# A GRU, attention and experts on one core: the weights brought in during the recurrence in pieces

## The edit

Each expert's load becomes three, one per product (gate, up, down), each with a semaphore of its own, and each store becomes three as well; for this the factors of an expert lie side by side in DRAM, U with its C. The load of a piece of the next expert but one is sent when the product that reads the piece has been copied out. The shared factors are loaded in 3 pieces, the small matrices in 4 and the attention weights in 24; one of these 31 pieces goes out per expert merged, after its third product. The waits count accordingly. The arithmetic is the same.

```diff
--- before.py
+++ after.py
@@ -227,7 +227,8 @@
         consts, bias_ok = sem("constants_ready"), sem("r_bias_summed")
         sh_pe, sh_cp = sem("shared_product"), sem("shared_copied")
         pair = lambda n: [sem(f"{n}_{u}") for u in range(2)]
-        ex_ld, ex_st = pair("expert_loaded"), pair("expert_stored")
+        ex_ld = [[sem(f"expert_loaded_{u}_{n}") for n in range(3)] for u in range(2)]
+        ex_st = pair("expert_stored")
         ex_p, ex_pc = sem("expert_product"), sem("expert_copied")
         wih_ld, whh_ld = [sem(f"wih_loaded_{g}") for g in range(NG)], sem("whh_loaded")
         xt_ld = pair("x_loaded")
@@ -297,8 +298,12 @@
         NE = 4
         assert len(EX_AT) == NE * UE and UE * NT == E and len(GI_AT) == 2 * NC
         EX_W = (FF, FF, D // 2, D // 2)
-        EX_U = (0, 1, 2, 2)
-        EX_C = (3 * RANK, 3 * RANK + FF, 3 * RANK + 2 * FF, 3 * RANK + 2 * FF + D // 2)
+        EX_PIECE = (0, 1, 2, 2)
+        EX_U = (0, RANK + FF, 2 * (RANK + FF), 2 * (RANK + FF))
+        EX_C = (RANK, 2 * RANK + FF, 3 * RANK + 2 * FF, 3 * RANK + 2 * FF + D // 2)
+        IN_PIECE = (slice(0, RANK + FF), slice(RANK + FF, 2 * (RANK + FF)), slice(2 * (RANK + FF), EIN))
+        OUT_PIECE = (slice(0, FFP), slice(FFP, 2 * FFP), slice(2 * FFP, EW))
+        STORED = 3 * 16
         EX_O = (0, FFP, 2 * FFP, 2 * FFP + D // 2)
 
         def like(ap, ref):
@@ -318,35 +323,45 @@
                 sp.dma_start(whh[:, :, g * D:(g + 1) * D], a["whh"][g].rearrange("p (k n) -> p k n", k=KD)).then_inc(whh_ld, 16)
             load_x(a["x_blocks"][1], 1)
             sp.dma_start(lam[0:1, 0:32], a["lambdas"]).then_inc(lam_ld, 16)
-            one_of = lambda ap: ap.rearrange("o p m -> (o p) m")
-            ex_v = a["experts"].rearrange("(i u) p m -> u i p m", u=UE)
+            def load_expert(e, n):
+                sp.dma_start(est[:, e % UE, IN_PIECE[n]], a["experts"][e][:, IN_PIECE[n]]).then_inc(ex_ld[e % UE][n], 16)
+
             for u in range(UE):
-                sp.dma_start(est[:, u, :], a["experts"][u]).then_inc(ex_ld[u], 16)
+                for n in range(3):
+                    load_expert(u, n)
                 sp.sem_inc(ex_st[u], 16)
-            sp.dma_start(stage[:], a["stage"]).then_inc(small_loaded, 16)
-            sp.dma_start(smalls[:], a["smalls"]).then_inc(small_loaded, 16)
-            sp.dma_start(wT[:].rearrange("p k n -> p (k n)"), a["attn_w"]).then_inc(ws_ld, 16)
-            cd_v = comb_d.rearrange("(i u) p n -> u i p n", u=UE)
-
-            def pass_experts(it, more):
-
-                for u in range(UE):
-                    sp.wait_ge(ex_pc, it * (NE * UE) + (NE * (u + 1) + 2))
-                    if isinstance(it, int):
-                        sp.dma_start(cd_v[u, it], ecomb[:, u, :]).then_inc(ex_st[u], 16)
-                        if more:
-                            sp.dma_start(est[:, u, :], a["experts"][UE * (it + 1) + u]).then_inc(ex_ld[u], 16)
+
+            SM_AT, WT_AT = SMALL // 4, 6 * KD * D // 24
+            wT_flat = wT[:].rearrange("p k n -> p (k n)")
+
+            def load_late(n):
+                if n < 3:
+                    at = slice(n * STAGE // 3, (n + 1) * STAGE // 3)
+                    sp.dma_start(stage[:, at], a["stage"][:, at]).then_inc(small_loaded, 16)
+                elif n < 7:
+                    at = slice((n - 3) * SM_AT, (n - 2) * SM_AT)
+                    sp.dma_start(smalls[:, at], a["smalls"][:, at]).then_inc(small_loaded, 16)
+                elif n < 31:
+                    at = slice((n - 7) * WT_AT, (n - 6) * WT_AT)
+                    sp.dma_start(wT_flat[:, at], a["attn_w"][:, at]).then_inc(ws_ld, 16)
+
+            def pass_experts(it):
+                for q in range(NE * UE):
+                    u, n = divmod(q, NE)
+                    sp.wait_ge(ex_pc, it * (NE * UE) + (q + 3))
+                    if n == 2:
+                        load_late(it * UE + u)
                     else:
-                        sp.dma_start(one_of(cd_v[u, bass.ds(it, 1)]), ecomb[:, u, :]).then_inc(ex_st[u], 16)
-                        sp.dma_start(est[:, u, :], one_of(ex_v[u, bass.ds(it + 1, 1)])).then_inc(ex_ld[u], 16)
-
-            for it in range(NT // 2 - 1):
-                for par in range(2):
-                    sp.wait_ge(gi_pe, (it * 2 + par + 1) * NC)
-                    load_x(a["x_blocks"][it * 2 + par + 2], par)
-                    pass_experts(it * 2 + par, True)
-            for i in range(NT - 2, NT):
-                pass_experts(i, i < NT - 1)
+                        piece, e = EX_PIECE[n], UE * it + u
+                        sp.dma_start(comb_d[e][:, OUT_PIECE[piece]], ecomb[:, u, OUT_PIECE[piece]]).then_inc(ex_st[u], 16)
+                        if e + UE < E:
+                            load_expert(e + UE, piece)
+
+            for it in range(NT):
+                if it < NT - 2:
+                    sp.wait_ge(gi_pe, (it + 1) * NC)
+                    load_x(a["x_blocks"][it + 2], it % 2)
+                pass_experts(it)
             for b in range(B):
                 if b:
                     sp.wait_ge(x2_d, b * KD)
@@ -362,7 +377,7 @@
             eot_v = eot.rearrange("p (i u) -> p u i", u=CB)
             shx_r = shx_d.rearrange("b i p d -> (b i) p d")
             for u in range(UE):
-                sp.wait_ge(ex_st[u], 16 * NT + 16)
+                sp.wait_ge(ex_st[u], STORED * NT + 16)
             sp.wait_ge(tab_pe, 1)
             for u in range(CB):
                 load_weights(eot[0:1, u:u + 1], u)
@@ -535,17 +550,17 @@
                 if u in EX_AT:
                     q = EX_AT.index(u)
                     x, n = divmod(q, NE)
-                    if n == 0:
-                        pe.wait_ge(ex_ld[x], it * 16 + 16)
+                    if n < 3:
+                        pe.wait_ge(ex_ld[x][n], it * 16 + 16)
                     pe.wait_ge(ex_pc, it * (NE * UE) + (q + 1))
-                    by_columns(K[5 - q % 2][:, 0:EX_W[n]], est[:, x, EX_U[n] * RANK:(EX_U[n] + 1) * RANK], est[:, x, EX_C[n]:EX_C[n] + EX_W[n]], True, True).then_inc(ex_p, 1)
+                    by_columns(K[5 - q % 2][:, 0:EX_W[n]], est[:, x, EX_U[n]:EX_U[n] + RANK], est[:, x, EX_C[n]:EX_C[n] + EX_W[n]], True, True).then_inc(ex_p, 1)
 
             def merge_shared(u):
                 if u in MERGE_AT:
                     n = MERGE_AT.index(u)
                     f, rhs, dst_ = merges[n]
                     if n == 0:
-                        pe.wait_ge(small_loaded, 32)
+                        pe.wait_ge(small_loaded, 7 * 16)
                     else:
                         pe.wait_ge(sh_cp, n)
                     by_columns(K[7][:, 0:rhs.shape[1]], st_sU[:, f, :], rhs, True, True).then_inc(sh_pe, 1)
@@ -576,7 +591,7 @@
             steps(NT - 2, 0, True)
             steps(NT - 1, 1, False)
 
-            pe.wait_ge(ws_ld, 16)
+            pe.wait_ge(ws_ld, 24 * 16)
             pe.wait_ge(h_kept, T)
 
             def projected(b, n):
@@ -819,7 +834,7 @@
                         q = EX_AT.index(u)
                         x, n = divmod(q, NE)
                         if n == 0:
-                            act.wait_ge(ex_st[x], it * 16 + 16)
+                            act.wait_ge(ex_st[x], it * STORED + 16)
                         act.wait_ge(ex_p, it * (NE * UE) + (q + 1))
                         cp(ecomb[:, x, EX_O[n]:EX_O[n] + EX_W[n]], K[5 - q % 2][:, 0:EX_W[n]]).then_inc(ex_pc, 1)
 
@@ -836,7 +851,7 @@
             steps(NT - 2, 0, True)
             steps(NT - 1, 1, False)
             for u in range(UE):
-                act.wait_ge(ex_st[u], 16 * NT + 16)
+                act.wait_ge(ex_st[u], STORED * NT + 16)
             def keep_projection(b, n):
                 if b < B:
                     act.wait_ge(pj_pe, b * NPJ + n + 1)
@@ -1027,7 +1042,7 @@
                     steps(it * 2 + par, par)
 
             for u in range(UE):
-                dve.wait_ge(ex_st[u], 16 * NT + 16)
+                dve.wait_ge(ex_st[u], STORED * NT + 16)
             ch(v.memset(x2T[:, :, 0:3], 0.0))
 
             bc = lambda ap, *s: ap.broadcast_to([P, *s])
@@ -1268,7 +1283,7 @@
         by_k(np.concatenate([L0_ffn_s_Rg, L0_ffn_s_Ru]).T),
         by_k(padded(L0_ffn_s_Rd.T, SFP)), by_k(padded(L0_ffn_Rd.T, FFP))], axis=1)
     out["stage"] = np.concatenate([L0_ffn_s_Ug, L0_ffn_s_Uu, L0_ffn_s_Ud, L0_ffn_s_Cg.T, L0_ffn_s_Cu.T, L0_ffn_s_Cd.T], axis=1)
-    out["experts"] = np.concatenate([L0_ffn_Ug, L0_ffn_Uu, L0_ffn_Ud, turned(L0_ffn_Cg), turned(L0_ffn_Cu), turned(L0_ffn_Cd)], axis=2)
+    out["experts"] = np.concatenate([L0_ffn_Ug, turned(L0_ffn_Cg), L0_ffn_Uu, turned(L0_ffn_Cu), L0_ffn_Ud, turned(L0_ffn_Cd)], axis=2)
     return out
```

## What the kernel has to compute

```python
x = x + attn(gru(cond_2048, x, W_ih, W_hh, b_ih, b_hh), l_q1, l_k1, l_q2, l_k2, wq, wk, wv, wo)
x = x + ffn(causal_depthwise_conv(x, cond_2048[:, None, :]), gate_w, Rg, Ru, Rd, Ug, Cg, Uu, Cu, Ud, Cd, s_Rg, ...)

def cell(h, x):                       # 512 steps in sequence, batch 4, width 512
    gi = x @ W_ih + b_ih
    gh = h @ W_hh + b_hh
    r = sigmoid(i_r + h_r)
    z = sigmoid(i_z + h_z)
    n = tanh(i_n + r * h_n)
    return (1.0 - z) * n + z * h

def ffn(xf, ...):                     # 32 experts, the best 4 per token, all of low rank 128
    rg, ru = xf @ Rg.T, xf @ Ru.T
    for Ug_e, Cg_e, Uu_e, Cu_e, Ud_e, Cd_e, w_e in experts:
        g = silu(rg @ Ug_e.T @ Cg_e.T)
        u = ru @ Uu_e.T @ Cu_e.T
        rd = g * u @ Rd.T
        y = y + w_e[:, None] * (rd @ Ud_e.T @ Cd_e.T)
    g = silu(xf @ s_Rg.T @ s_Ug.T @ s_Cg.T)
    u = xf @ s_Ru.T @ s_Uu.T @ s_Cu.T
    return y + g * u @ s_Rd.T @ s_Ud.T @ s_Cd.T
```

## Baseline

| what | value |
|---|---|
| time, median of 3 runs | 3153.43 us (3152.78 to 3159.9) |
| the profiled execution: time, span | 3153.05 us, 3151.2 us |
| busy share of TensorE, VectorE, ScalarE, GpSimd | 91%, 54%, 36%, 19% |
| chain of waits: TensorE, VectorE, ScalarE, "issue" | 48%, 27%, 10%, 7% |
| Sync's DMA queue q1 | 36242 packets, 157.04 MB |
| instruction queues q8 and q14 | 467 packets, 7.65 MB; 116 packets, 0.95 MB |
| experts loaded; merged experts stored | 32 x 800 KB; 32 x 640 KB |
| attention weights; small matrices; shared factors | 6144 KB; 1664 KB; 1152 KB |

### Its profile

How to read it: one execution, slowest core, us unless ns; L and a number is a source line. 1 busy time by engine, 2 the same in 40 slices (tenths; PEclk the granted TensorE clock), 3 DMA queues, 4 the chain that set the end, 5 groups by cost and what they waited for, 6 DMA issues and landing times.

```text
span 3151.2 us, 140799 instructions
## 1 busy us (share of the span) xinstructions
PE 2856.7 (91%) x61664; PEld 2152.5 (68%) x61664; DVE 1715.1 (54%) x7258; ACT 1124.7 (36%) x5068; POOL 595.2 (19%) x2298
## 2 busy tenths in 40 slices
PE   7999999999999999999999998998989987599990
PEld 6888887888888888887887645445445454477770
DVE  4666666666666666666666616336255264622226
ACT  3343343343333333333434325133142251144430
POOL 1222222222222222222222200000000000156650
PEclk9999999999999999999999998978989978799995
DMA  5101101010010101001010000000000000388878
GB/s 231 45 23 35 37 23 45 27 45 23 27 45 23 45 27 45 24 26 45 23 42 23 34 1 1 20 14 1 34 1 21 14 1 7 111 316 317 310 248 310
DMA packets 52569, 211.81 MB, mean 67 GB/s; under 512 B 7026, under 2 KB 9106, under 8 KB 49042
## 3 DMA queue, kind: packets, MB, share of 16 engines
q1 hardware_dynamic: 36242, 157.04, 13.9%
q0 software_dynamic: 13440, 41.98, 3.8%
q10 hardware_dynamic: 2304, 4.20, 0.3%
HBM read 146.56 MB, written 56.62 MB: 64 GB/s over the span
## 4 chain that ended last, share of the span: by engine, by line
PE 48%; DVE 27%; ACT 10%; issue 7%; DMA 4%; POOL 4%; POOLq 0%; SPq 0%; DVEq 0%; ACTq 0%
PE banks L506 17%; PE banks L593 9%; DVE arena L1001 4%; ACT arena L802 3%; PE banks L755 3%; POOL arena L424 3%; ACT arena L809 3%; DVE arena L1009 3%; DVE arena L1023 3%; PE banks L624 3%; DVE arena L1005 3%; DVE arena L1012 2%; DVE arena L1016 2%; DVE arena L1010 2%; PE banks L512 2%
## 5 line engine op out<-in xcount | busy, mean ns | idle before, releaser
L506 PE MATMUL banks<-arena 128*4 128x128 f32 x49152 | 1542.1, 273 | 60.2 <-issue 18.1
L506 PEld LDWEIGHTS banks<-arena 128*4 128x4 f32 x49152 | 1228.6, 87 | 343.1 <-DVE arena L1023 179.3
L1001 DVE STREAM_TRANSPOSE arena<-banks 128x128 f32<-128x128 f32 x512 | 163.5, 319 | 405.0 <-PE banks L506 405.0
L802 ACT ACTIVATE arena<-arena 128x16 f32<-128x16 f32 x512 | 116.3, 227 | 724.2 <-DVE arena L1005 724.2
L512 PE MATMUL banks<-arena 128*32 128x128 f32 (+2 forms) x7208 | 337.2, 296 | 18.2 <-issue 10.4
L785 ACT ACTIVATE arena<-banks 128x512 f32<-128x512 f32 (+5 forms) x457 | 194.4, 431 | 299.7 <-PE banks L637 83.1
L593 PE MATMUL banks<-arena 128*128 128x512 f32 x640 | 279.6, 595 | 1.4 <-POOL arena L426 1.4
L422 POOL TENSOR_TENSOR arena<-arena 128x8 f32<-128x8 f32 x512 | 108.2, 211 | 656.5 <-ACT arena L802 633.0
L512 PEld LDWEIGHTS banks<-arena 128*32 128x32 f32 x7208 | 214.5, 111 | 21.4 <-issue 19.8
L593 PEld LDWEIGHTS banks<-arena 128*128 128x128 f32 x640 | 121.7, 191 | 152.5 <-issue 152.5
L426 POOL COPY arena<-arena 128x16 f32<-128x16 f32 x512 | 109.7, 214 | 393.7 <-DVE arena L1023 393.7
(11 more groups left out here) (187 smaller groups left out, 3646.7 us busy)
## 6 DMA issues: line engine op xcount, KB each, us to landing
arena<-comb_d SPq DMA_DIRECT2D x96, 640.0 KB, 6.8
arena<-experts_dram SPq DMA_DIRECT2D x32, 800.0 KB, 6.3
comb_d<-arena SPq DMA_DIRECT2D x32, 640.0 KB, 3.8
arena<-y_d SPq DMA_DIRECT2D x16, 1024.0 KB, 8.7
arena<-attn_w_dram SPq DMA_DIRECT2D x1, 6144.0 KB, 33.3
arena<-x_blocks_dram SPq DMA_DIRECT2D x16, 256.0 KB, 6.5
arena<-x_columns_dram SPq DMA_DIRECT2D x4, 1024.0 KB, 5.9
shx_d<-arena POOLq DMA_DIRECT2D x4, 1024.0 KB, 4.7
```

The costliest lines, as they stand in the source:

```text
L506: last = mmul(group(n, j), h[:, u % 2, k // 2, :, 1].rearrange("p (b q) -> p b q", q=2)[:, :, k % 2], grouped(whh[:, k, n * D:(n + 1) * D] ...
L802: av(sig1[:, :, 2], pre1, ACT.Sigmoid).then_inc(A_in, 1)
L1001: v.transpose(turned1[:].rearrange("p f b q -> p f q b"), in_chunks(K[0])).then_inc(turned_1, 1)
```

## Measured

Change in run time: -0.72%.

The kernel after takes 3130.72 us (median of 5 runs, 3125.95 to 3138.36), beside 3153.43 us before. The ratio is 0.9928, with a 95% interval of 0.9901 to 0.9954: it is faster by some 23 us.

What follows compares the result with a forecast made beforehand. The prediction took the 512-step recurrence, with TensorE starved of instructions behind bulk transfers, as what the change acts on: 25 us back there plus about 2 before the first step, 3153 − 27 = 3126 us, range 3112 to 3146.

Steps and rivals of the forecast that it cites:

- The main cause: In the recurrence, instruction fetches queue behind bulk transfers and TensorE stands still; some 30.5 us lost, 25 expected back.
- a burst a third of the size ends before the instructions in hand do: At expert bursts: TensorE ran dry 5.6 us after one began, so instructions in hand outlast a third-size burst.
- The 9 MB at the start: Late-needed weights sent with the first weights cause early TensorE waits of 3.49 and 2.42 us; the change removes them there.
- The terms of the sum: 25 us back in the recurrence, including the 2.42 us wait, plus about 2 before the first step: 27 us.
- this step of the sum: Before the first step: about 2 of the 3.49 us wait back, as first weights and two experts still crowd it.
- The other side: In the recurrence, every burst starves a fetch whatever its size: 121 us lost, time about 3240 us; slower given 0.06.

Runs made afterwards that it cites:

- the late weights alone: Kernel before with only the late weights cut into 31 spread pieces, each expert still loaded and stored whole: 3139.76 us, ratio 0.9977; recurrence 1770.4 us.
- the pieces sent together: Changed kernel, same small rows, but an expert's three stores and three loads go out together after its fourth product: 3131.47 us, ratio 0.9942; recurrence 1748.4 us.

## Looking back

### Why the prediction was right, and where its sum was off

**What it came to.** Forecast were 3126 us, 27 us less than before; measured were 3130.72 us, about 23 us less (3153.43 before, ratio 0.9928, interval 0.9901 to 0.9954). The range of 3112 to 3146 us held it.

**The main cause.** It is the one that was predicted. Before, each expert went out to DRAM and the next came in as one burst of 640 + 800 KB, in rows of 5120 and 6400 bytes, and behind such a burst TensorE ran out of instructions: it stood still with "issue" and no engine or buffer as the reason. The recurrence of 512 steps lost 30.5 us beside its undisturbed pace of 3.407 us a step, and after the change it loses 1.8: from the first to the last state update 1771.3 us became 1742.6. A wait for data is excluded: with an extra store of 1440 KB for each of 30 experts, which no instruction of the recurrence waits for, added to the changed kernel, the recurrence took 1793.2 us and TensorE stood still behind the stores in the same way. The recurrence's matmuls themselves took 273 ns in the mean in the kernels before, after and with the extra store.

That the waits end with an instruction fetch can be read from the times of the packets in the trace. Queue q8, of kind "instruction", brought 467 packets of 16384 bytes in the kernel before, one every 3.8 us in the median. Beside the burst that began at 255.95 us none started between 253.98 and 261.02 us; TensorE ran dry at 261.56 and went on at 263.43, 1.5 us after that packet had ended. The DMA view from 254.1 to 261 us, then from 261 to 263.43 us (packets, MB, share of 16 engines):

```profile
q1 hardware_dynamic: 274, 1.44, 60.8%
...
q1 hardware_dynamic: 158, 0.30, 33.1%
q8 instruction: 1, 0.02, 2.3%
```

Between 60 and 1770 us TensorE started no weight load for over 1 us sixteen times before the change, and never after it. Each of the sixteen waits ended 1.25 to 1.58 us after the end of a packet of q8, and each of the 24 in the kernel with the extra store 1.19 to 1.55 us after one. That such a packet held the very instructions that TensorE lacked remains an inference. The Trainium skill says in "Runtime: NRT & Kernel Launch", section "Instruction fetch mechanics", that each sequencer streams its program in 16 KiB blocks over its own DMA queue, at a cost that is mostly hidden. The packets of 16384 bytes agree, and the 20.6 us of "issue" waits of TensorE's matmuls between 60 and 1770 us of the kernel before show that here it was not hidden.

**That a burst a third of the size ends before the instructions in hand do.** This held, but it is half of the reason. The recurrence in the four combinations, all with the late weights spread out:

| rows of an expert | one burst of 1440 KB | three bursts, four or more steps apart |
|---|---|---|
| long (5 to 6.25 KB) | 1770.4 us (six transfers: 1781.2) | 1746.0 us |
| short (1.5 to 2.5 KB) | 1748.4 us | 1742.6 us (the change) |

Either remedy alone brings back 22 to 24 us of the recurrence, and the other then adds 3 to 6. Each length is that of one profiled execution, but the times of the runs agree with their order: on one chip, at a granted clock of 0.950 or 0.951, the kernel before took 3166.8 us (median of 8 runs), the late weights alone 3165.5 (one run), long rows in three bursts 3135.2 (4 runs) and short rows in one burst 3133.9 (2 runs). The prediction named the shorter bursts and overlooked the shorter rows, which the change brings along because an expert's row is cut into three. In the mean a packet of Sync's queue occupied its DMA engine for 0.197 us in a burst of long rows and for 0.084 us in one of short rows. That an instruction packet has to wait for fewer bytes of data ahead of it on each engine would explain it. The Trainium skill, in "DMA: Bandwidth & Descriptors", section "Queues, rings and completion order", says that each DMA engine takes its queues in turn and switches only at the end of a packet, which typically holds 9 to 17 descriptors. The better result with short rows is compatible with that. It isn't proved: what the profile counts as a packet need not be one in that sense, and the longest interval between instruction packets around a burst was 6.0 us with long rows in two transfers and 5.1 with short rows, but 5.4 with long rows in six transfers, which lost the most. Six transfers of long rows lost 10.8 us more than two. Of this, 5.0 us are longer "issue" waits of the matmuls (28.7 us in place of 23.7 between 60 and 1770 us); TensorE's granted clock can account for the rest: behind waits of 2.0 to 3.0 us it fell from 1.00 to 0.50 (1.2 GHz), for 13.7 us in all, where it stayed at 1.00 with two transfers. At half speed that time is worth at most 6.9 us, an estimate from this figure. Why the waits were longer was not settled.

**The 9 MB at the start.** The prediction charged these late-needed weights with a wait of 2.42 us in the first steps and with part of a wait of 3.49 us before them. In the changed kernel with the weights put back whole at the start the recurrence took 1749.4 us, 6.8 more than without them; so this part of the gain is real, and small beside the bursts. Before, the steps up to 60 us lost some 4.8 us: besides the wait of 2.42 us there was one of 0.75, and behind the first of them TensorE ran at 1.2 GHz for a while (window, length, busy times, granted clock, DMA share, GB/s):

```profile
40.20:43.60 3.40, 3.40 (x76) 2.53 (x68) 0.52 (x3) 0.66 (x3) 0.00 (x0) 0.50 1.01 426
```

After the change the clock is 1.00 from 34 to 60 us, and these steps lose nothing. Yet the late weights alone left the recurrence at 1770.4 us, 0.9 less than before: the gains of the two parts don't add up singly. There too the steps up to 60 us lost nothing, but those behind lost about 29.6 us where they had lost 25.6, and the matmuls waited 23.7 us by "issue" between 60 and 1770 us, where it had been 20.6; what decides how hard a single burst hits was not looked into.

**The terms of the sum.** In the steps 25 us were expected back; 28.7 came. Before the first step 2 us of a wait of 3.49 were expected back, and this step of the sum failed: the wait is still 3.22 us, because the first weights, x and two experts alone keep the DMA engines busy through that time (a share of 0.93 from 20 to 25.7 us). The first state update did come 0.9 us earlier (33.9 us in place of 34.8), but in two other kernels with the same start, that with the extra store and that with the pieces sent together, it came at 36.5 and 36.0 us, so this is not shown to be a gain. What is missing from the sum is the stretch behind the recurrence: attention and experts, whose code is unchanged, took 8.5 us longer in the profiled execution (1353.4 us in place of 1344.9). That looks like variation, not like an effect of the change, though repeated profiles of one kernel would be needed to show it: in eight profiles of kernels that share this code it took 1331.0 to 1353.4 us, and the changed kernel with the weights put back at the start had the shortest. The granted clock of TensorE went with it, 0.91 of full speed in the two shortest and 0.89 in the four longest, and the same 5302 matmuls kept TensorE busy for 1105 to 1109 us in the former and for 1131 to 1136 us in the latter. The kernel before varied in the same way: in 31 runs on one chip it took from 3136 us, at a granted clock of 0.963, to 3176 us, at 0.949. That the total fell within 5 us of the forecast is therefore luck in part: the steps gave back 3.7 us more than expected, and the stretch behind them took 8.5 away.

**The other side.** The rival was that every burst starves TensorE whatever its size, 121 us for about 127 bursts. With these 127 bursts the loss was 1.8 us. It is refuted for bursts up to 576 KB.

### What to carry to other kernels

A large transfer that no engine waits for can still cost time when an engine with a long unrolled program runs close to its supply of instructions: look for "issue" waits of that engine a few microseconds behind each burst, see whether they end just after a packet of the instruction queue, and compare the pitch of undisturbed steps with the total. Cut the burst in time, or cut its rows; here either brought back 22 to 24 us of 30 without the other. Where a stretch of unchanged code varies by 20 us, judge such a change by the stretch that it acts on, and by several runs.

### What was not expected of the hardware

- Rows of 1.5 to 2.5 KB did less harm than rows of 5 to 6.25 KB in bursts of the same size: the recurrence took 1748.4 us with them, and 1770.4 or 1781.2 us with long rows.
- Splitting a burst of long rows into six transfers sent together made it worse, not better: 1781.2 us in place of 1770.4.
- TensorE's waits of 2 to 3 us cost more than their length where the granted clock fell behind them: to 0.50, for 13.7 us in all, with six transfers of long rows, and for as long with the extra store. It didn't always: behind a wait of 2.16 us in the former it stayed at 1.00.
- The stretch of attention and experts varied between 1331.0 and 1353.4 us in eight profiles, at a granted clock of 0.91 to 0.89.
